# Expert phases of a macaron block: uneven chunks, combinations inside the tile loop, biases on VectorE, first weights as stationary side

## The edit

The chunks become 8, 24, 24 and 8 tiles of tokens, with 23, 55, 55 and 23 slot tiles, 156 as before, in 54 groups of up to three. VectorE combines the first 12 of 16 fetches inside the tile loop, at fixed tiles. The gate's bias, the first bias and the second bias are added on VectorE: the first as one column per 128 hidden channels, since the first product now comes out turned. For this ScalarE copies the tile's first weights to one of three fixed places, TensorE takes them as the stationary side in four matmuls of 128 columns, and the GELU's output is the stationary side of the second product. The hidden transposes and their copies are gone, and a phase no longer spreads the first bias over the partitions. The core of the diff:

```diff
-        CHUNKS = 4
         TOKEN_TILES = B * TILES
-        CHUNK_TOKENS = TOKEN_TILES // CHUNKS
+        CHUNK_TOKENS = (8, 24, 24, 8)
+        CHUNKS = len(CHUNK_TOKENS)
+        CHUNK_SLOTS = [(2 * n * P + EXPERTS * (P - 1)) // P for n in CHUNK_TOKENS]
+        TOKEN_AT = [sum(CHUNK_TOKENS[:c]) for c in range(CHUNKS)]
+        SLOT_AT = [sum(CHUNK_SLOTS[:c]) for c in range(CHUNKS)]
+        SLOT_TILES = sum(CHUNK_SLOTS)
         GROUP = 3
-        CHUNK_GROUPS = 13
-        CHUNK_SLOTS = GROUP * CHUNK_GROUPS
-        assert 2 * CHUNK_TOKENS * P + EXPERTS * (P - 1) < (CHUNK_SLOTS + 1) * P
-        GROUPS = CHUNKS * CHUNK_GROUPS
-        SLOT_TILES = CHUNKS * CHUNK_SLOTS
+        slot_groups = [(c, at, min(GROUP, CHUNK_SLOTS[c] - at)) for c in range(CHUNKS) for at in range(0, CHUNK_SLOTS[c], GROUP)]
+        GROUPS = len(slot_groups)
+        assert GROUPS % 2 == 0 and sum(CHUNK_TOKENS) == TOKEN_TILES
+        group_of = [(g, k) for g, (c, at, n) in enumerate(slot_groups) for k in range(n)]
+        chunk_of = [c for c in range(CHUNKS) for t in range(CHUNK_TOKENS[c])]
+        last_group = [max(g for g, one in enumerate(slot_groups) if one[0] == c) for c in range(CHUNKS)]
+        combine_at = {84: 0, 88: 1, 92: 2, 96: 3, 100: 4, 104: 5, 108: 6, 112: 7, 142: 8, 146: 9, 150: 10, 154: 11}
         GW = GROUP * C
         UP_LEAD = 3
+        UP_BANKS = 5
+        W_BUFS = 3
+        GELU_BUFS = 3
...
-        b1_rows = scratch([P, EXPERTS * HID])
-        b2_row = scratch([1, EXPERTS * HID])
+        b1_wide = scratch([P, EXPERTS * HID])
+        w1_now = scratch([P, W_BUFS, HID])
+        b2_rows = scratch([P, EXPERTS * HID])
...
-                if t % CHUNK_TOKENS == 0:
-                    last = (t // CHUNK_TOKENS + 1) * CHUNK_GROUPS - 1
+                if t in TOKEN_AT:
+                    last = last_group[chunk_of[t]]
                     for g in (last - 1, last):
                         pool.wait_ge(y_stored[g % 2], 16 * (call * GROUPS // 2 + g // 2 + 1))
...
-            link(nc.vector.tensor_reduce(r_max[:, :], logits, AX_X, ALU.max))
-            nc.vector.tensor_tensor(prob[:, :, :], logits, over(r_max[:, :], EXPERTS), ALU.subtract).then_inc(shifted_ready, 1)
...
+            nc.vector.tensor_tensor(prob[:, :, :], prob[:, :, :], over(r_max[:, :], EXPERTS), ALU.subtract).then_inc(shifted_ready, 1)
...
+            link(nc.vector.tensor_copy(b1_wide[:, :].rearrange("p (e h) -> p e h", e=EXPERTS)[:, :, 0:HCH], b1[:, :, :]))
+            dve.wait_ge(b2_loaded, 16 * (call + 1))
...
             def add_bias(t):
 
-                at = dve.value_load(expert_at[0:1, t:t + 1].bitcast(I32), min_val=0, max_val=(EXPERTS - 1) * HID)
-                up_bank = bank[1 + t % UP_LEAD]
+                at = expert[t] = dve.value_load(expert_at[0:1, t:t + 1].bitcast(I32), min_val=0, max_val=(EXPERTS - 1) * HID)
+                up_bank = bank[1 + t % UP_BANKS].rearrange("p (k t) -> p k t", k=HCH)
                 dve.wait_ge(up_ready, tiles_done + t + 1)
-                nc.vector.tensor_tensor(up_bank[:, :], up_bank[:, :], b1_rows[:, bass.ds(at, HID)], ALU.add).then_inc(biased, 1)
+                nc.vector.tensor_tensor(up_bank, up_bank, over(b1_wide[:, bass.ds(at, HCH)], P), ALU.add).then_inc(biased, 1)
 
             def expert_out(g):
 
-                dve.wait_ge(expert_ready, base + g + 1)
+                first = SLOT_AT[slot_groups[g][0]] + slot_groups[g][1]
+                dve.wait_ge(expert_down, tiles_done + first + slot_groups[g][2])
                 if g >= 2:
                     dve.wait_ge(y_stored[g % 2], 16 * ((call * GROUPS + g) // 2))
-                nc.vector.tensor_copy(y_out[:, g % 2, :], bank[6 + g % 2][:, 0:GW]).then_inc(y_ready, 1)
-
-            for g in range(2):
-                turned_rows(g)
-            for t in range(UP_LEAD):
-                add_bias(t)
-            for t in range(SLOT_TILES):
-                g, k = divmod(t, GROUP)
-                if k == 1 and g + 2 < GROUPS:
-                    turned_rows(g + 2)
-                if t + UP_LEAD < SLOT_TILES:
-                    add_bias(t + UP_LEAD)
-                if k == 1 and g >= 1:
-                    expert_out(g - 1)
-            expert_out(GROUPS - 1)
-
-            for n in range(FETCHES):
+                for k in range(slot_groups[g][2]):
+                    step = nc.vector.tensor_tensor(y_out[:, g % 2, k * C:(k + 1) * C], bank[6 + g % 2][:, k * C:(k + 1) * C],
+                                                   b2_rows[:, bass.ds(expert.pop(first + k), C)], ALU.add)
+                step.then_inc(y_ready, 1)
+
+            def combine(n):
...
+            for g in range(2):
+                turned_rows(g)
+            for t in range(UP_LEAD):
+                add_bias(t)
+            for t in range(SLOT_TILES):
+                g, k = group_of[t]
+                if k == 0 and g + 2 < GROUPS:
+                    turned_rows(g + 2)
+                if t + UP_LEAD < SLOT_TILES:
+                    add_bias(t + UP_LEAD)
+                if k == 0 and g >= 1:
+                    expert_out(g - 1)
+                if t in combine_at:
+                    combine(combine_at[t])
+            expert_out(GROUPS - 1)
+            for n in range(len(combine_at), FETCHES):
+                combine(n)
...
-            for e in range(EXPERTS):
-                for k in range(HCH):
-                    last = nc.tensor.matmul(bank[e][:, k * P:(k + 1) * P], b1[:, e, k:k + 1].to_broadcast([P, P]), ident[:, :],
-                                            start=True, stop=True)
-                last.then_inc(b1_spread, 1)
...
-                    nc.tensor.matmul(logits, xnT[:, j // 4, (j % 4) * P:(j % 4 + 1) * P], gate_w[:, :], start=True, stop=False)
-                    last = nc.tensor.matmul(logits, ones[0:1, :], gate_b[:, :], start=False, stop=True)
+                    last = nc.tensor.matmul(logits, xnT[:, j // 4, (j % 4) * P:(j % 4 + 1) * P], gate_w[:, :], start=True, stop=True)
...
             def up(t):
 
-                g, k = divmod(t, GROUP)
-                expert[t] = pe.value_load(expert_at[0:1, t:t + 1].bitcast(I32), min_val=0, max_val=(EXPERTS - 1) * HID)
+                g, k = group_of[t]
                 if k == 0:
                     pe.wait_ge(xsT_ready, base + g + 1)
-                if t >= UP_LEAD:
-                    pe.wait_ge(gelu_ready, tiles_done + t - UP_LEAD + 1)
-                nc.tensor.matmul(bank[1 + t % UP_LEAD][:, :], xs_T[:, g % 2, k * P:(k + 1) * P], w1[:, bass.ds(expert[t], HID)],
-                                 start=True, stop=True).then_inc(up_ready, 1)
-
-            def turn_hidden(t):
-
-                pe.wait_ge(gelu_ready, tiles_done + t + 1)
-                if t >= 2:
-                    pe.wait_ge(hT_ready, tiles_done + t - 1)
-                for k in range(HCH):
-                    last = nc.tensor.transpose(bank[4 + t % 2][:, k * P:(k + 1) * P], gelu[:, t % 2, k * P:(k + 1) * P], ident[:, :])
-                last.then_inc(h_turned, 1)
+                if t >= UP_BANKS:
+                    pe.wait_ge(gelu_ready, tiles_done + t - UP_BANKS + 1)
+                pe.wait_ge(w1_copied, tiles_done + t + 1)
+                for c in range(HCH):
+                    last = nc.tensor.matmul(bank[1 + t % UP_BANKS][:, c * P:(c + 1) * P], w1_now[:, t % W_BUFS, c * P:(c + 1) * P],
+                                            xs_T[:, g % 2, k * P:(k + 1) * P], start=True, stop=True)
+                last.then_inc(up_ready, 1)
 
             def down(t):
 
-                g, k = divmod(t, GROUP)
-                at = expert.pop(t)
+                g, k = group_of[t]
+                at = pe.value_load(expert_at[0:1, t:t + 1].bitcast(I32), min_val=0, max_val=(EXPERTS - 1) * HID)
                 if k == 0 and g >= 2:
                     pe.wait_ge(y_ready, base + g - 1)
                 into = bank[6 + g % 2][:, k * C:(k + 1) * C]
-                nc.tensor.matmul(into, ones[0:1, :], b2_row[:, bass.ds(at, C)], start=True, stop=False)
-                pe.wait_ge(hT_ready, tiles_done + t + 1)
+                pe.wait_ge(gelu_ready, tiles_done + t + 1)
                 for c in range(HCH):
-                    last = nc.tensor.matmul(into, hidden_T[:, t % 2, c * P:(c + 1) * P], w2[:, bass.ds(at + c * C, C)],
-                                            start=False, stop=(c == HCH - 1))
-                if k == GROUP - 1:
-                    last.then_inc(expert_ready, 1)
+                    last = nc.tensor.matmul(into, gelu[:, t % GELU_BUFS, c * P:(c + 1) * P], w2[:, bass.ds(at + c * C, C)],
+                                            start=(c == 0), stop=(c == HCH - 1))
+                last.then_inc(expert_down, 1)
 
             for g in range(2):
...
             for t in range(SLOT_TILES):
-                g, k = divmod(t, GROUP)
-                if k == 1 and g + 2 < GROUPS:
+                g, k = group_of[t]
+                if k == 0 and g + 2 < GROUPS:
```

(111 more changed lines are left out.)

55 lines of the change are left out of this document (26 added, 29 removed).

## The program it belongs to

```python
def _L1_ffn_ref(x, gate_w, gate_b, w1, b1, w2, b2):
    # D = 128, H = 512, E = 8 experts, K = 2 per token
    gate_logits = jnp.einsum('bsd,de->bse', x, gate_w) + gate_b
    weights = jax.nn.softmax(gate_logits, axis=-1)
    top_w, top_idx = jax.lax.top_k(weights, K)
    top_w = top_w / jnp.sum(top_w, axis=-1, keepdims=True)
    out = jnp.zeros_like(x)
    for e in range(E):
        w_e = jnp.sum(jnp.where(top_idx == e, top_w, 0.0), axis=-1)
        h = jax.nn.gelu(jnp.einsum('bsd,dh->bsh', x, w1[e]) + b1[e], approximate=False)
        y = jnp.einsum('bsh,hd->bsd', h, w2[e]) + b2[e]
        out = out + w_e[..., None] * y
    return out
...
x = x + 0.5 * _L0_ffn_ref(_layernorm(x), ...)
x = x + _L0_attn_ref(_layernorm(x), ...)
x = x + 0.5 * _L0_ffn_ref(_layernorm(x), ...)
x = x + 0.5 * _L1_ffn_ref(_layernorm(x), ...)
x = x + _L1_attn_ref(_layernorm(x), ...)
x = x + 0.5 * _L1_ffn_ref(_layernorm(x), ...)
```

## Where the time went without the edit

| what | value |
|---|---|
| time, median of 3 | 11466.44 us |
| profiled execution | 11471.17 us |
| its span | 11469.4 us |
| TensorE busy | 8526.6 us (74%) |
| VectorE busy | 9504.8 us (83%) |
| ScalarE busy | 7190.6 us (63%) |
| GpSimd busy | 6366.0 us (56%) |
| 10775 to 10825 us: TensorE busy, granted clock | 50.0 of 50 us, 0.50 |
| 11100 to 11200 us: TensorE, VectorE, ScalarE busy | 100.0, 36.0 and 37.5 us |
| the same: granted clock | 1.00 |
| 11375 to 11450 us: TensorE busy, GpSimd busy | 0 and 56.0 of 75 us |
| phase at the end: first scatter, end of the loop, last combination | 10862, 11364, 11453 us |
| one pass of the loop, per tile, five TensorE pieces | 2.80 us |

### Its profile

The page is one execution under the profiler, slowest core; times in us unless marked ns, Lnnn a source line. Parts: engine busy times, 40 slices in busy tenths (PEclk is TensorE's granted clock), DMA queues, the critical chain, the costliest instruction groups (busy, mean ns, idle before and its releaser), DMA issues.

```text
span 11469.4 us, 92890 instructions
## 1 busy us (share of the span) xinstructions
PE 8526.6 (74%) x24491; PEld 4076.8 (36%) x24491; DVE 9504.8 (83%) x9883; ACT 7190.6 (63%) x8772; POOL 6366.0 (56%) x3262
## 2 busy tenths in 40 slices
PE   4533567857888777778877888787877778777696
PEld 3322355523333333333333333333333333333464
DVE  7766763369999999999999999999999999999533
ACT  1222222367777777777777777777777777777332
POOL 0000005256676767677667676776766776677452
PEclk7666668989889999999998998999999889999798
DMA  3000002157777777777777777877777777887322
GB/s 89 0 0 0 0 0 73 53 192 266 268 265 263 269 265 270 268 262 269 258 269 268 260 268 263 272 263 261 268 263 265 269 261 262 267 270 271 112 81 60
DMA packets 810511, 2323.40 MB, mean 203 GB/s; under 512 B 117897, under 2 KB 261914, under 8 KB 810058
## 3 DMA queue, kind: packets, MB, share of 16 engines
q1 hardware_dynamic: 793674, 2284.55, 59.2%
q0 software_dynamic: 16384, 33.59, 1.0%
HBM read 2253.57 MB, written 64.23 MB: 202 GB/s over the span
## 4 chain that ended last, share of the span: by engine, by line
DVE 45%; PE 35%; issue 9%; ACT 7%; POOL 3%; DVEq 1%; SPq 0%; DMA 0%; POOLq 0%; ACTq 0%
DVE arena L1952 18%; DVE psum L1942 11%; PE psum L1614 10%; PE psum L1537 6%; PE psum L1112 3%; PE psum L1612 3%; PE psum L1090 2%; ACT psum L1740 2%; DVE arena L1881 1%; ACT L1733 1%; ACT xn L1718 1%; DVE arena L1928 1%; DVE arena L1934 1%; PE psum L1099 1%; DVE stats L1913 1%
## 5 line engine op out<-in xcount | busy, mean ns | idle before, releaser
L1825 POOL TENSOR_TENSOR arena<-arena 128x1024 f32<-128x1024 f32 x2048 | 5061.4, 2474 | 2341.9 <-DVE arena L1952 1872.1
L1614 PE MATMUL psum<-arena,ident 128*128 128x512 f32 x8192 | 4444.4, 668 | 1227.1 <-POOL arena L1825 1220.4
L1952 DVE TENSOR_TENSOR_SCAN arena<-arena,psum 128x1024 f32<-128x1024 f32 x2048 | 4681.4, 2286 | 261.3 <-DVE psum L1942 7.3
L1740 ACT ACTIVATE psum<-arena 128x1024 f32<-128x1024 f32 x2048 | 2091.7, 1022 | 1331.7 <-DVE arena L1952 1329.2
L1614 PEld LDWEIGHTS psum<-arena,ident 128*128 128x128 f32 x8192 | 1586.3, 207 | 3749.2 <-POOL arena L1825 2174.6
L1942 DVE TENSOR_TENSOR psum<-arena,psum 128x1024 f32<-128x1024 f32 x2048 | 2483.1, 1212 | 171.7 <-ACT psum L1740 171.2
L1733 ACT ACTIVATE arena<-arena,m_col 128x1024 f32<-128x1024 f32 x2048 | 2326.3, 1139 | 4.5 <-POOL arena L1851 2.2
L1537 PE MATMUL psum<-arena 128*128 128x512 f32 x2048 | 967.4, 595 | 68.6 <-ACT arena L1661 68.6
L851 POOL MEMSET arena<- 128x8 f32 x2 | 0.2, 104 | 1625.1 <-DVEq L345 1615.5
L1612 PE MATMUL psum<-arena 128*128 128x512 f32 x512 | 395.7, 866 | 363.9 <-DVE arena L1881 358.8
L886 POOL DMA_INDIRECT arena<-expert_rows,arena x256 | 242.8, 948 | 606.8 <-DVE x L1014 358.0
(11 more groups left out here) (243 smaller groups left out, 9818.3 us busy)
## 6 DMA issues: line engine op xcount, KB each, us to landing
arena<-bc_rows SPq DMA_DIRECT2D x4096, 512.0 KB, 5.1
arena<-tap_rows SPq DMA_DIRECT2D x64, 512.0 KB, 5.3
arena<-sorted_rows SPq DMA_DIRECT2D x104, 192.0 KB, 2.7
expert_rows<-arena SPq DMA_DIRECT2D x104, 192.0 KB
sorted_rows<-zero_row SPq DMA_DIRECT2D x4, 2496.0 KB, 20.2
bc_rows<-arena SPq DMA_DIRECT2D x64, 128.0 KB, 1.9
arena<-in_L_attn_fw_in_W_dram SPq DMA_DIRECT2D x36, 128.0 KB, 6.0
arena<-in_L_attn_bw_in_W_dram SPq DMA_DIRECT2D x36, 128.0 KB, 5.8
```

What stands on the lines that cost most here:

```text
L1614: last = nc.tensor.matmul(y_bank[:, cols[g]], ident[:, :], prod[:, q % BUFS, cols[g]], start=False, stop=(s == STATE - 1))
L1740: act.activation(slot_bank[q % 2], b_all[:, q % B_BUFS, :], ACT.Copy).then_inc(b_copied, 1)
L1825: pool.tensor_tensor(prod[:, q % BUFS, :], state[:, q % BUFS, :], c_all[:, q % C_BUFS, :], ALU.mult).then_inc(multiplied, 1)
L1952: nc.vector.tensor_tensor_scan(state[:, q % BUFS, along], decay[:, along], driven[:, along], 0.0, ALU.mult, ALU.add).then_inc(scanned, 1)
```

## A guess before measuring

TensorE was taken to bound the tile loops. 33 us before the slots are known plus 160 us to the phase's end made 193 us per phase, 386 us for two, less a little for waits: likeliest 11090 us, range 11035 to 11165.

## On the chip

The kernel after the change takes 11007.49 us (median of 3 runs, 11007.44 to 11011.87) against 11466.44 us: 459 us less, ratio 0.96 with a 95% interval of 0.9578 to 0.9622.

What follows compares the result with a forecast made beforehand.

Steps and rivals of the forecast that it cites:

- That TensorE bounds the loop and its price per tile is the gain: Tile loop: TensorE's row is full at clock 1.00, VectorE and ScalarE have 36 and 37 us of work.
- The new tile at 2.29 us: Tile loop: a tile loses hidden transposes and second bias, its first product becomes 1.09 us; 2.80 us becomes 2.29 us.
- What that does to the end: Loop and phase end: third chunk's fetches start near 345 us, 64 more issue to 426, phase ends near 431 against 591.
- the likeliest time: Whole kernel: 11090 us, within a range of 11035 to 11165 us.
- The gate stage: Before the slots are known: the gate's bias matmul, 33 us of a 210 us chain, goes; 28 us counted after copy waits.
- The spread of the first biases, about 8 us: Before the slots are known: no longer spreading the first biases gives about 8 us per phase.
- The wait at the border of the small first chunk: Tile loop: 23 tiles end at about 78 us, scatters at 81; TensorE waits, enters the second chunk near 88 us.
- The tail: After the loop: 64 fetches took about 85 us; now chunks one to three are fetched inside the loop.

## Afterwards

### Why the prediction had the cause right and the time too high

The main cause: TensorE, which set the pace of the tile loop and of the gate stage, lost work that cost it more than its own length. The loop's tile fell from 2.91 us (0.86, 0.44, 0.41 and 1.09 us for first product, hidden transposes, bias product and second product, and 0.11 us of the rows' turn) to 1.89 us (0.89, 0.89 and 0.11 us), with TensorE busy without a gap at full clock before and after, and the gate stage from 79.8 us to 40.2 us. The share of each part was measured by putting it back alone into the kernel after, which takes 11007.5 us:

| put back alone | time | against the kernel after |
|---|---|---|
| second bias as a product of one row on TensorE | 11159.4 us | +152 us |
| four transposes per tile on TensorE (what they write is not used) | 11117.7 us | +110 us |
| all combinations behind the loop | 11092.2 us | +85 us |
| gate's bias as a product of one row on TensorE | 11087.2 us | +80 us |
| even chunks | 11005.8 us | -2 us |

The first four add up to 427 of the 459 us. They were not put back together, and the rest was not taken apart, nor was the first product's turned form tried by itself.

Point by point:

- **That TensorE bounds the loop and its price per tile is the gain: right.** The prediction read it from a full TensorE row against 36 to 37 us of the other engines in 100 us. ScalarE's copy of the weights (0.63 us a tile) and VectorE's second bias (three additions of 0.28 us for three tiles) fit under it, as forecast. The four added transposes, 0.44 us of TensorE time a tile, made the two phases 50.1 and 50.8 us longer, all of 0.44 us over the 115 tiles between the pause and the third chunk's end. The rest of their 110 us lies between the phases, and its cause is open.
- **The new tile at 2.29 us: the step that failed.** The prediction took away the bias product's 0.41 us and the transposes' 0.44 us, and priced both products at the 1.09 us that the second product had in the chain. But that 1.09 us held empty time, which no product needed and which belonged to the bias product. With the one-row bias products of the old kernel made 128 rows deep, in the same order and with the same waits, the bias product fell from 0.41 to 0.22 us and the second product behind it from 1.09 to 0.89 us, and the kernel from 11469.7 us (its median in that comparison) to 11335.2 us with not one instruction of the loop taken out. So a one-row product between products of 128 rows cost 0.61 us in the loop: 0.22 us of its own and 0.2 us of empty time on either side. Put back alone into the kernel after, it took the second product from 0.89 to 1.09 us again. Without it both products take 0.89 us, and the tile 1.89 us: 0.40 us less than forecast. The 2.80 us that the prediction compared its 2.29 us with left out the rows' turn, which its 2.29 us held; like for like the tile before is 2.91 us. The forecast time doesn't rest on that.
- **What that does to the end.** The 110 tiles from the second chunk's start to the third chunk's end take 44 us less TensorE time than forecast (0.40 us each), and the third chunk is stored 308 us after the first scatter in place of the forecast 345. That is only 37 us earlier, though TensorE also goes on 3 us earlier after the pause, since five tiles of the first chunk that the forecast had finished by then (9.5 us) are also done after the wait at the chunk's border. The 64 fetches behind it are as forecast, and the phase ends at 395 us in place of 431. Over two phases this is 72 of the 83 us by which the likeliest time was too high.
- **The gate stage: mis-sized the same way.** The prediction took the bias product's share of the chain, 33 us, and cut it to 28 us for waits on copies. The stage gave 39.6 us: at half clock too, the gate products themselves fell from 0.53 to 0.43 us once no one-row product stood between them, and no new wait came. With that bias alone put back the kernel took 80 us more, 40 us per phase.
- **The spread of the first biases, about 8 us: too much.** From the phase's begin to the first gate product the time fell by 1.4 us. The spread and its last copy (7.42 and 0.60 us) are gone from the chain, but they had hidden most of the row statistics and GpSimd's scale (3.19 and 1.65 us in the chain): ScalarE now starts its first normalised rows 6.6 us after the phase's begin, where it was 8.1 us.
- **The wait at the border of the small first chunk: right in place and time, and it takes the whole worth of the uneven chunks.** The prediction had TensorE enter the second chunk 88 us after the slots are known; it turns the second chunk's first rows 85 us after the first scatter, following a pause of 19 us in which its clock falls. But the prediction had all 23 tiles of the first chunk done by then, and 18 are, as the rows are turned two groups ahead of the products. With four even chunks the kernel takes 11005.8 us, the same: the first tile comes 20 us later, and nothing waits at the border, since GpSimd's rate of scatters and not the size of the first chunk sets how far the rows are ready. Behind the loop 32 fetches are left there, and the last fetch starts 387 us after the first scatter against 390.
- **The tail: right.** Combinations in the loop free the ring of fetches, so that GpSimd starts the last 64 when the third chunk is stored and not when the loop has ended. With all combinations behind the loop GpSimd stood idle for 84 us and the kernel took 85 us more.

One page of the Trainium skill bears on the empty time: TensorEngine Tiling (Array Packing), Key Properties, says that a change of tiling mode drains TensorE. The trace agrees in place: 0.2 us of empty time at full clock where the row count changes and none where it stays. The runs changed only the number of rows; that a product of one row runs in another tiling mode, and that the array is drained for it, no run here shows by itself. The Trainium skill's page TensorE: Matmul & The Clock Gate, LDWEIGHTS (loading the stationary operand), says that loading a stationary side of 32 rows takes as long as one of 128. The trace agrees for one row as well: a load of 1x128 takes 182 ns and one of 128x128 191 ns, so the excess isn't in the length of the load. What differs is when the loads run: over 100 us of the loop they stand idle for 5.7 us ahead of the bias product and 4.1 us ahead of the second product, and for 0.0 us ahead of either with 128-row bias products. That doesn't tell cause from effect.

### What to carry to other kernels

A one-row product that adds a bias is not to be priced by its own row in the chain: its neighbours hold as much empty time again, so compare them with the same product where no such neighbour stands, and put the bias on an engine with idle time, or spread the row over all 128 rows, which alone gave 134 us here. Before cutting a first chunk small, ask what rate feeds the second: if the feeder sets it, the wait only moves to the border. Where a ring of fetches is freed by work behind a loop, the loop's length is added to the tail, and a few consumptions inside the loop take it out.

### What was not expected of the hardware

- The empty time around a one-row product is 0.2 us on either side in the loop at the full 2.4 GHz, and about 0.1 us on either side of the short gate products at 1.2 GHz (pairs of 0.53 and 0.52 us against 0.43 and 0.43 us). The gate products move 8 columns and the loop's 128, and the runs don't tell which of columns and clock makes the difference.
- Four products of 128 columns with a stationary side each (0.89 us) cost nearly the same as one product of 512 columns with a single one (0.86 us, in the loop before the change). The chain puts none of that down to weight loads, though the loads too are busy for 50.00 of 50 us in the new loop, where they had 36 of 50 before.
- The combinations in the loop, which bring VectorE from 61 to 109 operations in 50 us, take nothing from TensorE: 450 instructions in 50 us with them and 451 without.
